# Cross attention and a quantised FFN on 8 cores: gate and up rows of tiles 2 and 3 turned by transposing DMAs, the engines' orders laid anew

## The edit

Four rows of blocks (gate and up of tiles 2 and 3) are no longer turned by TensorE. A new step, q_made, takes the rounding constant off and writes the whole numbers as bf16 over the turned x (the tile xnt, read for the last time by the scores), and a transposing DMA on SyncE's queue turns them into q_t; these four DMAs stand between w_down:0 and w_down:1. Two row vectors (inv_inter and s_down) are loaded repeated on all 128 partitions and not spread by VectorE. The orders of all engines are new: which engine does a step, and when. All six checks are ScalarE's and stand before its last copy. TensorE gets eight pairs of spare 128x128 products ("warm"). The bias of the exponent is made by a tensor_scalar and not by a tensor_tensor. Every tile's output is stored in halves, in an order given by STORES. The parts left out below are the names of the new steps in the tables, the semaphores, and the counts that the second round waits for.

```diff
@@ -20,7 +20,11 @@
 SCALE_MIN = 1e-8
 LIMIT = 10.0
 WARM_UP = 12
+SPARE = 2
+SPARE_IN_GATE = 7
+SPARE_IN_SCORE = 7
 LAID_OUT = 4
+TURNED_BY_DMA = {"gate": (2, 3), "up": (2, 3), "inter": ()}
 QUADRANT = 32
 
 
@@ -32,49 +36,49 @@
 
 
 LOADS = """
-x0_half:0 x0_half:1 x:1 ctx_t:0 smooth_rows:0 other_rows:0 x:2 ctx:0 ctx_t:1 ctx_t:2 x:3 ctx:1 ctx:2 w_gate:0
-ctx_t:3 w_gate:1 ctx:3 w_up:0 w_up:1 w_down:0 w_down:1
+x0_half:0 x0_half:1 x:1 ctx_t:0 other_rows:0 smooth_rows:0 x:2 ctx:0 ctx_t:1 x:3 ctx_t:2 ctx:1 ctx:2 w_gate:0
+inv_inter:0 ctx_t:3 ctx:3 w_gate:1 w_up:0 w_up:1 s_down:0 w_down:0 turn_gate:2 turn_up:2 turn_gate:3 turn_up:3
+w_down:1
 """
-LAST_HALVES = (0, 1)
-ADDED_BY_DMA = ()
+STORES = "half0:0 half0:1 half1:0 half0:2 half1:1 half1:2 half0:3 half1:3"
 DVE_ORDER = """
-x_stats0:0 x_stats1:0 x_mean:0 x_stats1:1 x_stats0:1 x_mean:1 spread_inv_gate:0 row_max:0 exp_bias:0 x_stats1:2
-spread_inv_up:0 exp_inv:0 x_stats0:2 x_mean:2 y_made0:0 y_made1:0 y_mean:0 spread_s_down:0 row_max:1 exp_bias:1
-y_var:0 spread_s_gate:0 x_stats0:3 x_t_kept0:2 exp_inv:1 x_stats1:3 x_mean:3 y_made0:1 most_up:0 row_max:2
-exp_bias:2 scale_up:0 inverse_up:0 y_made1:1 y_mean:1 most_gate:0 spread_inv_inter:0 exp_inv:2 inverse_gate:0
-y_made0:2 y_made1:2 y_mean:2 spread_s_up:0 row_max:3 exp_bias:3 y_var:2 smoothed_up:1 most_gate:1 scale_gate:1
-inverse_gate:1 exp_inv:3 most_up:1 y_made1:3 scale_up:1 y_made0:3 y_mean:3 inverse_up:1 most_gate:2 gate_made:0
-scale_gate:2 inverse_gate:2 most_up:2 up_made:0 inverse_up:2 inter_made:0 inter_clipped:0 gate_made:1
-most_gate:3 scale_gate:3 inverse_gate:3 most_inter:0 up_made:1 most_up:3 inverse_inter:0 gate_made:2
-inverse_up:3 rounded_up:3 up_made:2 inter_made:2 inter_clipped:2 most_inter:1 scale_inter:1 inverse_inter:1
-gate_made:3 most_inter:2 scale_inter:2 inverse_inter:2 up_made:3 inter_made:3 inter_clipped:3 down_scaled0:0
-down_scaled1:0 most_inter:3 down_scaled0:1 inverse_inter:3 down_scaled1:1 down_scaled0:2 res_added1:1
-down_scaled1:2 down_scaled0:3 res_added1:2 down_scaled1:3 res_added1:3 checked:3 checks_summed:0 judged:0
+x_stats1:0 x_stats0:0 x_mean:0 x_t_kept1:0 x_stats0:1 x_stats1:1 x_mean:1 spread_s_gate:0 spread_s_up:0
+row_max:0 exp_bias:0 x_stats0:2 x_stats1:2 exp_inv:0 x_mean:2 x_t_kept1:1 y_made0:0 y_made1:0 spread_inv_gate:0
+row_max:1 exp_bias:1 spread_inv_up:0 x_stats0:3 x_t_kept1:2 x_stats1:3 exp_inv:1 x_mean:3 y_made0:1 most_gate:0
+row_max:2 scale_gate:0 exp_bias:2 y_made1:1 x_t_kept0:3 inverse_gate:0 most_up:0 exp_inv:2 y_made0:2 y_made1:2
+scale_up:0 smoothed_gate:1 inverse_up:0 row_max:3 exp_bias:3 y_var:2 most_gate:1 most_up:1 scale_gate:1
+exp_inv:3 rounded_up:0 inverse_gate:1 y_made1:3 y_made0:3 scale_up:1 y_mean:3 most_gate:2 scale_gate:2
+inverse_up:1 gate_made:0 inverse_gate:2 most_up:2 q_kept_gate:1 scale_up:2 inverse_up:2 up_made:0 q_kept_up:1
+most_gate:3 scale_gate:3 inverse_gate:3 gate_made:1 most_up:3 inter_clipped:0 inverse_up:3 smoothed_inter:0
+up_made:1 gate_made:2 most_inter:0 inter_made:1 inter_clipped:1 scale_inter:0 up_made:2 inverse_inter:0
+rounded_inter:0 most_inter:1 gate_made:3 inverse_inter:1 inter_clipped:2 q_kept_inter:0 up_made:3 most_inter:2
+down_scaled0:0 inter_clipped:3 inverse_inter:2 down_scaled1:0 down_scaled0:1 most_inter:3 q_kept_inter:2
+scale_inter:3 inverse_inter:3 down_scaled1:1 checks_summed:0 down_scaled0:2 res_added1:1 down_scaled1:2
+down_scaled0:3 judged:0 down_scaled1:3 res_added1:3
 """
 ACT_ORDER = """
-x_centred:0 x_t_kept0:0 x_t_kept1:0 x_centred:1 exp_made:0 probs_t_kept:0 x_t_kept0:1 x_t_kept1:1 x_centred:2
-y_squared:0 exp_made:1 probs_t_kept:1 x_t_kept1:2 x_centred:3 exp_made:2 x_t_kept0:3 probs_t_kept:2 y_squared:1
-x_t_kept1:3 rounded_gate:0 y_squared:2 exp_made:3 probs_t_kept:3 q_kept_gate:0 q_kept_up:0 rounded_gate:1
-silu_loaded:0 y_squared:3 q_kept_gate:1 silu_made:0 rounded_gate:2 q_kept_up:1 rounded_up:2 q_kept_gate:2
-silu_made:1 rounded_gate:3 q_kept_up:2 q_kept_gate:3 silu_made:2 q_kept_inter:0 q_kept_up:3 checked:0
-silu_made:3 rounded_inter:2 q_kept_inter:1 checked:1 q_kept_inter:2 rounded_inter:3 q_kept_inter:3 checked:2
-checked:4 checked:5
+x_centred:0 x_t_kept0:0 x_centred:1 exp_made:0 probs_t_kept:0 x_t_kept0:1 x_centred:2 y_squared:0 exp_made:1
+probs_t_kept:1 x_t_kept0:2 x_centred:3 exp_made:2 probs_t_kept:2 y_squared:1 x_t_kept1:3 checked:0 y_squared:2
+exp_made:3 probs_t_kept:3 silu_loaded:0 q_kept_gate:0 rounded_gate:1 q_kept_up:0 y_squared:3 rounded_up:1
+rounded_gate:2 silu_made:0 q_made_gate:2 rounded_up:2 q_made_up:2 rounded_gate:3 q_made_gate:3 silu_made:1
+checked:1 silu_made:2 checked:2 checked:3 rounded_inter:1 silu_made:3 q_kept_inter:1 checked:4 rounded_inter:2
+checked:5 rounded_inter:3 q_kept_inter:3
 """
 POOL_ORDER = """
-x_rstd:0 x_rstd:1 x_rstd:2 y_rstd:0 y_normed:0 smoothed_up:0 smoothed_gate:0 x_rstd:3 rounded_up:0 scale_gate:0
-y_var:1 y_rstd:1 y_normed:1 smoothed_gate:1 y_rstd:2 y_normed:2 smoothed_gate:2 smoothed_up:2 rounded_up:1
-y_var:3 y_rstd:3 y_normed:3 scale_up:2 smoothed_gate:3 smoothed_inter:0 smoothed_up:3 scale_inter:0 inter_made:1
-scale_up:3 rounded_inter:0 inter_clipped:1 smoothed_inter:1 smoothed_inter:2 rounded_inter:1 smoothed_inter:3
-res_added0:0 scale_inter:3 res_added1:0 res_added0:1 res_added0:2 res_added0:3
+x_rstd:0 x_rstd:1 y_mean:0 x_rstd:2 y_var:0 y_rstd:0 y_normed:0 smoothed_gate:0 x_rstd:3 smoothed_up:0 y_mean:1
+rounded_gate:0 y_var:1 y_rstd:1 y_normed:1 y_mean:2 smoothed_up:1 y_rstd:2 y_normed:2 smoothed_gate:2
+smoothed_up:2 y_var:3 y_rstd:3 y_normed:3 smoothed_gate:3 smoothed_up:3 inter_made:0 scale_up:3 rounded_up:3
+q_made_up:3 smoothed_inter:1 inter_made:2 scale_inter:1 smoothed_inter:2 inter_made:3 scale_inter:2
+smoothed_inter:3 res_added1:0 res_added0:0 res_added0:1 res_added0:2 res_added1:2 res_added0:3
 """
 PE_ORDER = """
-x_turned0:0 x_turned1:0 scored:0 x_turned1:1 x_turned0:1 probs_turned:0 attended0:0 attended1:0 scored:1
-x_turned0:2 x_turned1:2 probs_turned:1 attended0:1 scored:2 attended1:1 x_turned0:3 probs_turned:2 x_turned1:3
-attended0:2 attended1:2 scored:3 q_turned_up:0 q_turned_gate:0 probs_turned:3 attended0:3 attended1:3
-projected_gate:0 q_turned_gate:1 projected_up:0 q_turned_up:1 projected_gate:1 q_turned_gate:2 projected_up:1
-q_turned_up:2 projected_gate:2 q_turned_gate:3 projected_up:2 q_turned_inter:0 q_turned_up:3 projected_gate:3
-projected_up:3 lowered0:0 q_turned_inter:1 lowered1:0 q_turned_inter:2 lowered0:1 lowered1:1 lowered0:2
-q_turned_inter:3 lowered1:2 lowered0:3 lowered1:3 flag_summed:0
+warm:0 warm:1 x_turned1:0 x_turned0:0 warm:2 warm:3 scored:0 x_turned1:1 warm:4 probs_turned:0 x_turned0:1
+attended0:0 attended1:0 scored:1 x_turned1:2 x_turned0:2 probs_turned:1 attended0:1 scored:2 attended1:1
+x_turned0:3 probs_turned:2 x_turned1:3 attended0:2 attended1:2 scored:3 warm:5 q_turned_gate:0 probs_turned:3
+warm:6 attended1:3 attended0:3 q_turned_up:0 projected_gate:0 q_turned_gate:1 projected_up:0 q_turned_up:1
+projected_gate:1 projected_up:1 projected_gate:2 projected_up:2 projected_gate:3 q_turned_inter:0 projected_up:3
+q_turned_inter:1 lowered0:0 lowered1:0 lowered0:1 warm:7 q_turned_inter:2 lowered1:1 lowered0:2 q_turned_inter:3
+lowered1:2 flag_summed:0 lowered0:3 lowered1:3
 """
 
 
...
@@ -107,6 +111,7 @@
     CHECKS = 3 * WCOLS // CHECK
     SPLIT = 2048
     SMOOTH_ROWS = {"inv_gate": (0, D), "inv_up": (D, 2 * D)}
+    REPEATED = ("inv_inter", "s_down")
     ROWS = SMOOTH_ROWS | {"s_gate": (0, I), "s_up": (I, 2 * I), "inv_inter": (2 * I, 3 * I), "s_down": (3 * I, 3 * I + D)}
 
     with ExitStack() as stack:
@@ -159,6 +164,7 @@
         probs = sb("probs", [P, TILES, KEYS])
         probs_t = sb("probs_t", [P, TILES, P])
         yb = sb("yb", [P, TILES, D], BF16)
+        whole = xnt[:].rearrange("p t c q -> p t (c q)").bitcast(BF16).rearrange("p t (w d) -> p t w d", w=2)
         q_t = [sb("q_gate_t", [P, TILES, DC, P], BF16), sb("q_up_t", [P, TILES, DC, P], BF16)]
         gate = sb("gate", [P, TILES, I])
         inter = sb("inter", [P, TILES, I])
...
@@ -250,7 +256,7 @@
             t = n % TILES
             eng.wait_ge(*made("row_max", n))
             eng.wait_ge(*made("x_rstd", n))
-            eng.tensor_tensor(exp_bias[:, t, :], row_top[:, t, :], x_neg_rstd[:, t, :],
+            eng.tensor_scalar(exp_bias[:, t, :], row_top[:, t, :], x_neg_rstd[:, t, :], None,
                               ALU.mult).then_inc(signal("exp_bias", n), 1)
 
         def mean_y(eng, n):
@@ -299,6 +305,14 @@
             eng.tensor_scalar(rows, rows, q_inv[:, t, which:which + 1], ROUND,
                               ALU.mult, ALU.add).then_inc(signal("rounded_" + NAMES[which], n), 1)
 
+        def make_whole(eng, n, which):
+
+            t = n % TILES
+            eng.wait_ge(*made("scored", n))
+            eng.wait_ge(*made("rounded_" + NAMES[which], n))
+            eng.tensor_scalar(whole[:, t, which, :], quantised(which, t), -ROUND, None,
```

(124 more changed lines are left out.)

## What the kernel has to compute

```python
# x, ctx: (32, 128, 1024); H = 1024, I = 512, QMAX = 127
def attend(query, key):
    a = einsum('bqd,bkd->bqk', query, key)
    return einsum('bqk,bkd->bqd', softmax(a), key)

def quant(x, inv_smooth):                  # one scale for each row
    xs = x.astype(float32) * inv_smooth
    scale = maximum(max(abs(xs), axis=-1, keepdims=True) / QMAX, 1e-8)
    return clip(round(xs / scale), -QMAX, QMAX), scale

def ffn(x):                                # the weights hold whole numbers, as float32
    x = x.astype(bfloat16)
    qg, sg = quant(x, inv_gate)
    qu, su = quant(x, inv_up)
    gate = (qg @ w_gate.T) * sg * s_wgate
    up = (qu @ w_up.T) * su * s_wup
    inter = clip(silu(gate) * up, -10, 10).astype(bfloat16)
    qi, si = quant(inter, inv_inter)
    return (qi @ w_down.T) * si * s_wdown

x = x + attend(layernorm(x), ctx)
out = x + ffn(layernorm(x))
```

## Where the time went without the edit

| | before |
|---|---|
| time, median of 3 (lowest to highest) | 81.27 us (81.17 to 81.71) |
| the profiled execution: time, span of its slowest core | 81.64 us, 79.8 us |
| TensorE busy | 62.1 us (78%) |
| VectorE busy | 60.4 us (76%) |
| ScalarE busy | 48.0 us (60%) |
| GpSimd busy | 48.2 us (60%) |
| chain of waits, by engine | PE 32%, POOL 18%, DVE 13%, ACT 11%, DMA 11%, issue 6% |
| DMA queue of the loads and stores | 14.76 MB, 57.2% of 16 engines' span |

### One profiled run, no edit

How to read it: one execution, slowest core, us unless ns; L and a number is a source line. 1 busy time by engine, 2 the same in 40 slices (tenths; PEclk the granted TensorE clock), 3 DMA queues, 4 the chain that set the end, 5 groups by cost and what they waited for, 6 DMA issues and landing times.

```text
span 79.8 us, 1067 instructions; the slowest of 8 cores (77.1 to 79.8 us)
## 1 busy us (share of the span) xinstructions
PE 62.1 (78%) x318; PEld 38.3 (48%) x318; DVE 60.4 (76%) x127; ACT 48.0 (60%) x68; POOL 48.2 (60%) x56
## 2 busy tenths in 40 slices
PE   4998059979949979966999999969999999940000
PEld 4996059937828643953353555333643534300000
DVE  3960544597997899989999579998898998998100
ACT  6135250265665089657999963496796776999000
POOL 6822040004089997999999994999771499980000
PEclk9999955579988888888888888888888888888755
DMA  1998999999999999999983000000000000769200
GB/s 22 270 152 248 288 260 371 343 306 349 343 277 345 291 316 355 349 316 357 328 283 168 21 8 0 0 0 4 0 0 0 0 0 6 314 263 373 95 12 0
DMA packets 3479, 14.84 MB, mean 186 GB/s; under 512 B 392, under 2 KB 392, under 8 KB 2696
## 3 DMA queue, kind: packets, MB, share of 16 engines
q1 hardware_dynamic: 3472, 14.76, 57.2%
HBM read 12.66 MB, written 2.10 MB: 185 GB/s over the span
## 4 chain that ended last, share of the span: by engine, by line
PE 32%; POOL 18%; DVE 13%; ACT 11%; DMA 11%; issue 6%; SPq 2%; DVEq 0%; ACTq 0%; POOLq 0%
DMA contexts<-ctx_t 11%; POOL contexts L281 8%; ACT junk_act L539 8%; PE score_ps L758 7%; PE wide_ps L828 7%; POOL yb L273 4%; PE wide_ps L771 4%; POOL y_rstd L455 3%; DVE inter_b L307 3%; PE up_ps L813 3%; PE turn_ps L746 3%; PE score_ps L813 3%; PE gate_ps L813 3%; DVE most L611 2%; PE turn_ps L784 2%
## 5 line engine op out<-in xcount | busy, mean ns | idle before, releaser
L281 POOL TENSOR_TENSOR contexts<-yb,smooth_all 128x1024 f32<-128x1024 bf16 x7 | 14.9, 2147 | 0.3
L758 PE MATMUL score_ps<-contexts,xnt 128*128 128x128 f32 x64 | 10.3, 330 | 3.1 <-DMA contexts<-ctx_t 3.1
L758 PEld LDWEIGHTS score_ps<-contexts,xnt 128*128 128x128 f32 x64 | 10.0, 242 | 5.1 <-DMA contexts<-ctx_t 3.3
L771 PE MATMUL wide_ps<-contexts,probs_t 128*128 128x512 f32 x16 | 9.2, 694 | 1.4 <-ACT probs_t L500 1.4
L611 DVE TENSOR_REDUCE most<-contexts 128x1 f32<-128x1024 f32 x8 | 9.7, 1208 | 0.7 <-POOL contexts L281 0.7
L539 ACT ACTIVATE junk_act<-w_f 128x2048 bf16<-128x2048 uint16 x5 | 9.5, 1906 | 0.2
L828 PE MATMUL wide_ps<-w_f,qi_t 128*128 128x512 bf16 x32 | 9.3, 434 | 0.1
L813 PE MATMUL gate_ps<-w_f,q_gate_t 128*128 128x512 bf16 x32 | 9.1, 434 | 0.2 <-DVE gate L633 0.2
L481 ACT ACTIVATE ys<-xs,x_mv 128x1024 f32<-128x1024 f32 x4 | 4.6, 1148 | 6.3 <-DVE x_mv L578 6.2
L445 POOL TENSOR_TENSOR x_var<-x_mv,eps 128x1 f32<-128x1 f32 x4 | 0.8, 190 | 12.2 <-DVE x_mv L578 12.2
L572 DVE BATCH_NORM_STATS2 x_st<-xs 128x6 f32<-128x512 f32 x8 | 5.2, 673 | 3.7 <-DMA xs<-x 3.7
(11 more groups left out here) (81 smaller groups left out, 125.4 us busy)
## 6 DMA issues: line engine op xcount, KB each, us to landing
contexts<-ctx_t SPq DMA_DIRECT2D x4, 512.0 KB, 10.2
contexts<-ctx SPq DMA_DIRECT2D x4, 512.0 KB, 14.0
w_f<-w_gate SPq DMA_DIRECT2D x2, 1024.0 KB, 18.9
w_f<-w_up SPq DMA_DIRECT2D x2, 1024.0 KB, 25.1
w_f<-w_down SPq DMA_DIRECT2D x2, 1024.0 KB, 28.6
xs<-x SPq DMA_DIRECT2D x3, 512.0 KB, 8.2
out<-xs SPq DMA_DIRECT2D x3, 512.0 KB, 2.7
xs<-x SPq DMA_DIRECT2D x2, 256.0 KB, 2.8
```

The lines of the kernel that those rows point to most:

```text
L281: eng.tensor_tensor(smooth[which][:, t, :], yb[:, t, :], inv[which], ALU.mult).then_inc(signal("smoothed_" + NAMES[which], n), 1)
L758: last = pe.matmul(scores, xnt[:, t, c, :], cts[:, t, c, :], start=(c == 0), stop=(c == DC - 1))
L771: pe.matmul(wide_ps[h][:], probs_t[:, t, :], cs[:, t, half(h)], start=True, stop=True).then_inc(signal(f"attended{h}", n), 1)
```

## A guess before measuring

TensorE was taken to set the pace from about 38 us, the weight checks the end. 81.27 - 1 (down stage) - 0.5 (VectorE) - 1.5 (end) = 78.3, plus 0.3 for repeated rows: 78.6 us, range 76.4 to 83.5.

## Measured

Run time went up by 2.4%.

The changed kernel takes 83.78 us (82.94 to 84.09, 6 runs) against 81.29 us (81.17 to 81.85, 6 runs) for the kernel before: a ratio of 1.0239, 95% interval 1.0157 to 1.0321. It is 2.4% slower.

A forecast was written before the change was run, and what follows sets the result against it.

The forecast's parts named there:

- TensorE sets the pace from 38 us on, the chain of waits lies on it, and it loses 2.8 us of turns: TensorE until the last down products: busy 9.2 to 9.9 us of every 10; four 0.7 us turns leave it.
- The whole-number passes take about 1.1 us each: Gate and up rows of tiles 2 and 3: three ScalarE passes and one GpSimd pass, each about 1.1 us.
- A transposing transfer lands in 2.5 to 3.5 us: DMA turns of 256 KB on idle engines: 2.5 to 3.5 us, hidden for tile 2, half seen for tile 3.
- w_down:1 comes at about 60 us, so the down stage gains 1 us: Load queued behind all four turns: expected about 60 us, where the first down product started (60.83 us); gain about 1 us.
- the likely case: Down weights' load behind the turns: w_down:1 at about 60 us, with the kernel forecast at 78.6 us.
- a risk: Transposing transfers of 5 us or more: w_down:1 at 67 us or later, kernel about 87 us; slower by over 1%: 0.19.
- The checks leave the end, worth about 1.5 us, as the last store then bounds it: Kernel end: checks finish before the last tile, flag about 4 us earlier; last store lets about 1.5 us through.
- VectorE's small steps get shorter, as it waits less on the port: VectorE's multiply (2.55, 1.04, 0.69 us) and exponent bias (0.16 to 0.87 us): fewer port waits, about 0.5 us left after more copies.

## Afterwards

### Why the prediction was wrong

It forecast 78.6 us (76.4 to 83.5) and a gain; the kernel became 2.4% slower, 83.78 us.

**The main cause.** The second half of the down weights, w_down:1, stands in SyncE's queue behind four transposing transfers, and each of these is sent out only when its quantised rows are made. So the 1 MB load, which before went out at 16 us without waiting for any computation, goes out at 54.1 to 57.7 us and lands 5.4 to 7.7 us later; on six of eight cores TensorE stands ready and waits 0.9 to 3.1 us for it. With this load alone moved ahead of the four transfers the kernel took 81.28 us, a ratio to before of 0.9919 instead of 1.0239. With no transposing transfer at all, but the load held until about 55 us, it took 83.13 us (1.0266), and without that hold 81.01 us (0.9933). The late load costs 3.2 to 3.3% in either pair (2.6 to 2.7% by the medians of all executions). On the other two cores the turned up rows of tile 3 come 2.4 and 3.9 us late, and the load has landed when the first down product is due.

**Step by step.**

- *TensorE sets the pace from 38 us on, the chain of waits lies on it, and it loses 2.8 us of turns.* Half right. TensorE was busy over 9 us of every 10 and does lose the turns, but the chain before ran through GpSimd, VectorE and ScalarE until 53.75 us and on TensorE only behind that. So of the four turns only the last (up of tile 3) stood in the chain. In the changed kernel TensorE waits 5.2 us for the DMA on the slowest core. Put back on TensorE, the turns cost nothing that the runs resolve (0.9933 against 0.9919, the load early in both). That the three earlier turns were worth little for this reason is argued from the chain and not tested by a run.
- *The whole-number passes take about 1.1 us each.* Right for ScalarE (1.05 us), wrong for the one on GpSimd (2.80 to 2.81 us on every core), which the estimate took at 1.1. The last transfer and the load behind it both wait for this pass, so the 1.7 us missing in the estimate lie straight on the path.
- *A transposing transfer lands in 2.5 to 3.5 us.* Right for most: the medians on the slowest core are 3.1 and 3.4 us from issue. Too low for the last one, which took 3.3 to 5.7 us over the eight cores; with no load behind it in the queue it took 3.0 to 4.5 us.
- *w_down:1 comes at about 60 us, so the down stage gains 1 us.* This is the step that failed. A transfer that waits for computed rows holds the load behind it, and in the likely case the price of that was put at nothing. A much later load was weighed as a risk, at 87 us for the kernel; 60 us was taken as the likely case, and as harmless. The load needs 4.8 to 6.2 us on idle engines and 5.4 to 7.7 us behind the transfers, and the late GpSimd pass comes on top. Over the cores of a profiled execution the first down product moved from a median of 60.2 to 62.3 us and from 60.8 to 64.0 us on the latest; the last one ends 3.7 us later.
- *The checks leave the end, worth about 1.5 us, as the last store then bounds it.* Right in size: in the profiled executions the span of the slowest core went on for 9.1 us behind its last down product, now for 7.8 us. Between that product and the median time there were 10.6 us, now 9.4 us, and 7.9 to 9.2 us in the variants. So the loss splits into 3.7 us for the later product less 1.2 us behind it; this only divides up the two measured times and is no second proof of them.
- *VectorE's small steps get shorter, as it waits less on the port.* Shorter they are: the bias of the exponent takes 0.21 us on the mean instead of 0.46, and VectorE's one multiply of gate and up 0.91 us, where three took 1.43 us on the mean. That it was the port is not shown, since the bias is made by another instruction and the other three multiplies are GpSimd's.

**Where the rest of the gain went.** Even with w_down:1 early the ratio to the kernel before is 0.9919 (interval 0.9825 to 1.0013) or, with the turns on TensorE, 0.9933 (0.9878 to 0.9989), and the medians of all executions show no gain (81.28 and 81.01 us against 81.01 us), where 3.3% was forecast. The new orders put the weight checks, 2.1 us each, ahead of roundings that TensorE waits for. With the turns on TensorE it waited 2.03 us on its slowest core for a rounding behind a check; with that check moved back the first down product came 2.1 us sooner in the median and the time was 80.28 us (0.9868, against 0.9933; the intervals overlap), and TensorE then waited 1.67 us behind the next check. What the checks no longer cost at the end they cost in the middle, at least in part. How the rest divides over the other moved steps stays open.

**A rival that fell.** VectorE's list stands still behind the first scaled down product, with tile 3's clipping behind it; clipping first brought the clip 2.2 us forward in the median of the cores and changed nothing in the time (82.87 us, 1.024).

**What stays open.** TensorE's clock falls on five of eight cores after waits for the DMA; with spare products in the waits it stayed above 0.96 on all cores of the profiled execution, and the time was 82.81 us (1.0202, interval 1.0072 to 1.0333), not told apart from the changed kernel. But on the latest core the spare products themselves held the first down product 1.4 us past the landing of the load, so how much the fallen clock costs is not known. The repeated rows and the stores by halves were not run alone; together with the new orders they do not make the kernel slower.

### What to carry to other kernels

A queue that sends out in order turns a transfer that waits for computation into a wait for every load behind it: send out all loads that wait for nothing first, and put such a transfer last, or reckon that the load goes out no earlier than the last such transfer ahead of it. To price a late load, take its time from issue to landing on an idle queue (here 4.8 to 6.2 us for 1 MB), and compare with when the consumer is ready on the latest core, not on the typical one. A busy engine need not be the one that the end hangs on: follow the chain before pricing work that is taken off it. Work taken off the end, such as a check, has to go where its engine has slack ahead of every consumer.

### What the runs showed that was not expected

- 1 MB from HBM into 128 partitions, alone on the queue and with the DMA engines idle, took 4.8 to 6.2 us from issue to landing.
- The loads go through in the order of the queue, also behind transposing ones: the median of 1 MB rose from 5.4 to 6.6 us. The Trainium skill, "DMA: Bandwidth & Descriptors", section "Queues, rings and completion order", says that each DMA engine consumes its descriptors in ring order; the trace agrees.
- Turning four times 256 KB added 4,224 packets under 512 B (4,696 against 472 with the turns on TensorE). It kept the engines 0.6 busy at 126 and 127 GB/s in the slices of 45 to 49 us, and 0.9 busy at 94 GB/s in the one from 55 us on, while the load of w_down:1 stood behind it; the load then ran at 367 GB/s. The Trainium skill, "DMA: Bandwidth & Descriptors", section "Latency and other measured facts", states 261 GB/s as the effective rate of a transposing DMA with a non-contiguous middle dimension; by that an estimate for the bytes of 256 KB would be 1.0 us, and the measured landing of 3.0 us or more decides here.
- The same pass (128x1024, float32 to bf16, one constant added) takes 1.05 us on ScalarE and 2.81 us on GpSimd. Yet GpSimd's normalising pass, the same instruction on the same shape and types, but with two values for each row in place of one constant, takes 1.19 us, in this kernel and in the one before. So 1.1 us was a fair estimate from the rows at hand, and neither the engine nor the types alone make the pass slow; why it is slow stays open.
- The granted clock of six of eight cores was about 0.8 from 20 to 24 us on before; in the changed kernel's profile it was over 0.9 on all cores for most of that stretch. Eight projections' products took 1.97 us there and 2.27 us before. The other executions of both kernels have cores at either value, so one profile of each does not show that the change raised the clock. Even so the changed kernel was slower: TensorE's speed was not what its end hung on.
